# Expert scores from two extra sets of weight columns, in a one-core wavelet, linear-attention and top-1-expert kernel

## The chip, the core and the metric

The kernel runs on one core of one Trainium2 chip. The metric is device time in microseconds (us), smaller is better. Five engines work side by side and meet at semaphores: TensorE (PE, matrix products into the PSUM banks), VectorE (DVE), ScalarE (ACT), GpSimd (POOL) and SyncE (SP, which here only starts transfers).

## What is computed

The input is x, 16 samples of 750 time steps by 256 channels. The reference, cut to its core:

```
h = low_pass_stride_2(low_pass_stride_2(x))              # (16, 192, 256): 3072 tokens
n = layernorm(h)
q, k, v = relu(n @ Wqkv.T)                               # 32 heads of 8 channels
vk  = sum over tokens of [v, 1] x k                      # per head
att = (vk @ q)[:8] / (vk @ q)[8]
h2  = h + att @ Wproj.T + bias
n2  = layernorm(h2)                                      # (h2 - mean) / sqrt(var + eps)
chosen = argmax(n2 @ gate.T)                             # one of 8 experts per token
out = h2 + n2 + n2 @ expert[chosen].T
```

## The kernel before

**Two phases.** The first works on pairs of samples: a pair is 384 tokens, three tiles of 128 rows, and there are 8 pairs. The second works on tiles of 128 tokens of one expert: the rows of h2, with their rstd, shift and token number beside them, were scattered to `sorted_rows` in device memory at an expert's place, and 31 tiles are loaded from there, normalised, multiplied by the expert's weights and scattered to the output.

**Steps of the first phase.** `step(s)` overlaps three pairs on every engine. Pair s+1 is filtered (`conv`), copied to `h` by ACT (L450), measured by DVE (`stats`, L530, and `mean_var`, L536), normalised by ACT (L401) and transposed by PE (L830) into the bank pair `tr_ps`, from which ACT takes `xT_hi` (L497) and DVE the rest, `xT_lo` (L735). Pair s gets its keys and values (`keys_values`, 128x512 products, one per tile and term), its queries, the product of keys and values (L957), the block diagonal `bd` (DVE L706, L709) and the product with the queries (L1011, L1014), after which DVE divides (L554 to L560). Pair s-1 has `att` transposed (L885), split into `attT_hi` (ACT L460) and `attT_lo` (DVE L673), projected, and added to `hb` = h + bias into `row` (DVE L717, L720; `hb` is POOL's, L368), and the rows are measured. Pair s-2 has its second normalised rows `xn2` (made by ACT in the step before) transposed into the same `tr_ps` (L830), copied by ACT to `x2T` (L414), multiplied by the gate on PE (`scores`, L849); DVE chooses the expert (`choose`, L576 to L584), PE counts ranks (L865 to L870), DVE makes places (`places`, L589 to L593), and POOL scatters the rows (L357).

**Products in three terms.** Each float32 product but the scores is split into fp32r parts, hi by hi, hi by lo, lo by hi, for each half of the 256 channels: six matrix instructions (`split_product`, L837).

**Order.** Every engine runs its own list in order, written out by hand in `step`. The loop body holds steps 3 and 4 and runs twice (3 to 6); steps -1, 0, 1, 2 stand ahead of it. Behind it steps 7, 8 and 9 drain the pipeline. There are two plans on DVE: an early one, made when six pairs are ranked, gives the rows of the first 11 tiles; a late one, in pieces between tiles 1 to 7, gives the rest (`r_off`, L661), after which SP starts those loads. In POOL's queue the scatters of pairs 6 and 7 stand before and behind the store of tile 0, and the stores of tiles 1 to 30 follow (L382).

Of the kernel before, what the change touches and what calls it, by code (L numbers as in the profile page):

```python
# [5 lines left out]
F32 = mybir.dt.float32  # L6
F32R = mybir.dt.float32r
# [40 lines left out]
def audio_tower(nc, x, taps, wqkvT, wprojT, bias, gateT, wexpT, const_c, out):  # L48
# [12 lines left out]
    RANK = 448  # L61
    NG = C // GRP
# [11 lines left out]
    with ExitStack() as ctx:  # L74
# [11 lines left out]
        wqkv_hi, wqkv_lo = sb("wqkv_hi", [P, KC, 3 * C], F32R), sb("wqkv_lo", [P, KC, 3 * C], F32R)  # L86
        wproj_hi, wproj_lo = sb("wproj_hi", [P, KC, C], F32R), sb("wproj_lo", [P, KC, C], F32R)
# [4 lines left out]
        def const(name):  # L92
# [34 lines left out]
        xn2 = two("xn2_", [P, TT, C])  # L127
        x2T = two("x2T", [P, KC, TT * P])

        wqkv = [xn2[k][:, :, :].rearrange("p t c -> p (t c)") for k in range(KC)]  # L130
# [32 lines left out]
        total = conv_ps[:, 0, 0:E]  # L163
        conv_tiles = [conv_flat[:, t * C:(t + 1) * C] for t in range(TT)]
        b4, b5, b6, b7 = [ctx.enter_context(nc.psum_tensor(f"ps{i}", [P, 512], F32)) for i in range(4, 8)]
        first_tiles = [b6[:, 0:C], b6[:, C:2 * C], b5[:, 0:C]]

# [6 lines left out]
        names = """taps_loaded const_loaded bias_loaded wqkv_loaded wproj_loaded wexp_loaded margin_stored zero_ready id_start  # L174
            eps_ready kv_ones warm_rows_zero filt_ps filt_ready wqkv_hi_ready wqkv_split
            wproj_hi_ready wproj_split wexp_plus wexp_hi_ready wexp_split rank_consts
            conv_done h_ready hb_ready stats1_done var1_ready std1_ready rstd1_ready shift1_ready xn1_ready
            t1_done xT_hi_ready xT_lo_ready kv_done kv_ready q_done q0_ready q1_ready vk_done bd_ready
            vkq_done den_copied rden_ready att_ready at_done attT_hi_ready attT_lo_ready proj_done h2_ready
            stats2_done var2_ready std2_ready rstd2_ready shift2_ready xn2_ready t2_done x2T_ready  # L180
            score_done smax_ready eq_ready key_ready kmax_ready onehot_ready
# [6 lines left out]
        def run_steps(eng, step):  # L188


# [7 lines left out]
            step(NP - 1, 1, NP // 2 + 1, nxt=False)  # L198
            step(NP, 0, NP // 2 + 1, nxt=False, now=False)
            step(NP + 1, 1, NP // 2 + 2, nxt=False, now=False, prev=False)  # L200
# [37 lines left out]
        def _(sp):  # L238
# [11 lines left out]
            load(0, 0)  # L250
            for k in range(KC):
                sp.dma_start(wqkv[k], wqkvT[k * P:(k + 1) * P, :]).then_inc(S["wqkv_loaded"], 16)
# [4 lines left out]
            sp.dma_start(gate[:, :, :], gateT.rearrange("(k p) o -> p k o", p=P)).then_inc(S["wproj_loaded"], 16)  # L257
# [48 lines left out]
        def _(pool):  # L306
            nc.gpsimd.memset(warm_rows[:, :], 0.0).then_inc(S["warm_rows_zero"], 1)  # L307
# [23 lines left out]
            def step(s, a, turn, now=True, prev=True, nxt=True, old=True):  # L331
                n = 1 - a
                if old and not prev:
                    tile(0, 0, 0)
# [773 lines left out]
```

## Time and profile before

| what | value |
|---|---|
| median of 3 runs | 214.71 us (214.69 to 215.18) |
| span of the profiled execution, first to last instruction | 213.3 us |
| PE busy | 191.0 us, 90% of the span |
| DVE, ACT, POOL busy | 125.5, 112.9 and 89.1 us |

The profiled execution has no time of its own beside its span; the span is 1.4 us under the median, which is what lies around the first and last instruction. PE's busy time counts each matrix instruction from its start to its end, and these overlap, so the start-to-start distance is the price of one more. In the rows below a name like `ps` or `bank` is a PSUM bank, `out<-in` is output and inputs, and what stands in square brackets is how long the engine sat idle before the row and who ended that.

### The profile page before, as it was taken

Reading aid. Unit: us, or ns where it says so; the run is one execution under the profiler, and the core shown is the slowest. Engines: PE = TensorE matmul, PEld = TensorE weight load, DVE = VectorE, ACT = ScalarE, POOL = GpSimd, SP = SyncE. Lnnn points to the kernel's source line nnn. Section 1 sums busy time; section 2 is a strip of 40 time slices with the busy share of each in tenths; the row PEclk is TensorE's granted clock in tenths of the full one; section 3 lists DMA queues with packets and bytes.
Section 4 is the critical chain, followed back from the end, with each engine's and each line's share of the span. In section 5 each row is a group of like instructions: output and inputs, shape, how many; then the busy total and the mean of one; then the engine's idle time right before and its main releaser. Section 6 shows DMA issues by size and latency. Waiting matters only on the chain.

```text
span 213.3 us, 5300 instructions
## 1 busy us (share of the span) xinstructions
PE 191.0 (90%) x1812; PEld 151.7 (71%) x1817; DVE 125.5 (59%) x463; ACT 112.9 (53%) x233; POOL 89.1 (42%) x131
## 2 busy tenths in 40 slices
PE   7899999898999999999999998999999877988700
PEld 4346858867897896896887887887767757988600
DVE  0064176597688458448629728558676974877600
ACT  2173766529826736736645663540575635887200
POOL 8116500080281172153154046033017777777770
PEclk9999999999999999999999999999999996999975
DMA  4999991598122620810011001002613547665210
GB/s 145 380 346 339 264 348 54 184 309 255 44 78 76 223 76 24 274 53 25 0 41 33 0 25 50 3 0 78 166 33 100 148 157 220 188 182 184 93 53 0
DMA packets 22411, 28.01 MB, mean 131 GB/s; under 512 B 2479, under 2 KB 20215, under 8 KB 22136
## 3 DMA queue, kind: packets, MB, share of 16 engines
q1 hardware_dynamic: 19752, 21.43, 33.2%
q0 software_dynamic: 2640, 6.34, 8.4%
q8 instruction: 11, 0.18, 0.4%
q14 instruction: 8, 0.07, 0.1%
HBM read 20.36 MB, written 8.31 MB: 134 GB/s over the span
## 4 chain that ended last, share of the span: by engine, by line
PE 65%; DVE 12%; ACT 7%; DMA 5%; issue 4%; POOL 2%; SPq 1%; POOLq 1%; DVEq 0%; ACTq 0%
PE ps L837 33%; PE bank L813 6%; PE ps L849 5%; PE bank L830 4%; PE ps L1014 3%; DMA xb<-in_x_dram 3%; ACT xn L401 3%; PE ps L790 3%; PE ps L957 2%; DMA xb<-sorted_rows 2%; PE ps L885 2%; POOL out_dram L382 2%; DVE stats L530 2%; PE ps L1011 2%; PE ps L1029 2%
## 5 line engine op out<-in xcount | busy, mean ns | idle before, releaser
L382 POOL DMA_INDIRECT out_dram<-xb,token x31 | 30.2, 975 | 10.2 <-issue 9.0
L357 POOL DMA_INDIRECT sorted_rows<-row,pos x24 | 25.3, 1053 | 18.1 <-DVE pos L593 10.4
L368 POOL TENSOR_TENSOR hb<-h,bias_bc 128x256 f32<-128x256 f32 x24 | 16.9, 737 | 26.5 <-DVE row L720 21.1
L340 POOL TENSOR_TENSOR seen_part<-seen,onehot 128x8 bf16<-128x8 bf16 x7 | 1.4, 203 | 56.6 <-DVE onehot L584 56.6
L837 PE MATMUL ps<-wexp_hi,xT_hi 128*128 x62 | 20.8, 336 | 2.4 <-DVE xb L779 2.1
L837 PE MATMUL ps<-wqkv_hi,xT_hi 128*128 128x512 f32 x48 | 20.1, 419 | 0.0
L514 ACT ACTIVATE xn<-xb 128x256 f32<-128x256 f32 x31 | 18.4, 594 | 2.8 <-DMA xb<-sorted_rows 2.7
L837 PE MATMUL ps<-wqkv_lo,xT_hi 128*128 128x512 f32 x48 | 18.9, 395 | 0.0
L837 PE MATMUL ps<-wqkv_hi,xT_lo 128*128 128x512 f32 x48 | 18.9, 394 | 0.0
L813 PE MATMUL bank<-xb,filt 128*32 128x256 f32 x280 | 18.0, 386 | 0.4 <-DMA xb<-in_x_dram 0.4
L530 DVE BATCH_NORM_STATS2 stats<-h 128x6 f32<-128x256 f32 x24 | 8.6, 415 | 16.3 <-ACT h L450 14.0
L837 PE MATMUL ps<-wexp_hi,xT_lo 128*128 x62 | 17.9, 289 | 0.0
L837 PE MATMUL ps<-wexp_lo,xT_hi 128*128 x62 | 17.9, 288 | 0.0
L510 ACT ACTIVATE xT_hi<-ps 128x256 fp32r<-128x256 f32 x31 | 11.8, 382 | 11.0 <-PE ps L1029 10.4
L497 ACT ACTIVATE xT_hi<-bank 128x768 fp32r<-128x768 f32 x8 | 6.5, 812 | 20.7 <-PE bank L830 20.7
L401 ACT ACTIVATE xn<-row 128x256 f32<-128x256 f32 x24 | 12.7, 592 | 8.2 <-DVE row L544 8.2
L771 DVE TENSOR_TENSOR xT_lo<-ps,xT_hi 128x256 fp32r<-128x256 f32 x31 | 13.1, 424 | 6.0 <-ACT xT_hi L510 4.8
L790 PE MATMUL ps<-warm_rows 128*128 128x512 bf16 x51 | 14.8, 427 | 1.6 <-POOL warm_rows L307 1.3
L837 PEld LDWEIGHTS ps<-wexp_hi,xT_hi 128*128 128x128 f32 x62 | 12.2, 197 | 4.7 <-issue 4.4
L830 PE MATMUL bank<-consts,xn 128*128 128x128 f32 x96 | 14.4, 279 | 1.3 <-ACT xn L401 1.1
L779 DVE TENSOR_TENSOR xb<-ps,xb 128x256 f32<-128x256 f32 x31 | 13.0, 419 | 3.6 <-PE ps L837 3.5
L706 DVE TENSOR_TENSOR bd<-ps,consts 128x512 f32<-128x512 f32 x8 | 5.5, 690 | 16.1 <-PE ps L957 16.0
(153 smaller groups left out, 495.9 us busy)
## 6 DMA issues: line engine op xcount, KB each, us to landing
xb<-in_x_dram SPq DMA_DIRECT2D x16, 640.0 KB, 6.8
xb<-sorted_rows SPq DMA_DIRECT2D x31, 129.5 KB, 2.6
xb<-in_x_dram SPq DMA_DIRECT2D x8, 256.0 KB, 3.8
wexp<-in_wexpT_dram SPq DMA_DIRECT2D x2, 1024.0 KB, 7.5
sorted_rows<-zero_row SPq DMA_DIRECT2D x1, 1036.0 KB, 14.3
xn<-in_wqkvT_dram SPq DMA_DIRECT2D x2, 384.0 KB, 6.7
out_dram<-xb,token POOLq DMA_INDIRECT x31, 2.9
sorted_rows<-row,pos POOLq DMA_INDIRECT x24, 2.9
```

The lines of the kernel that those rows point to most:

```text
L357: pool.indirect_dma_start(sorted_rows, bass.IndirectOffsetOnAxis(ap=pos[a][:, t:t + 1], axis=0), row[a][:, t, :], None, bounds_check=E * R ...
L368: ins = nc.gpsimd.tensor_tensor(hb[n][:, t * C:(t + 1) * C], h[n][:, t * C:(t + 1) * C], bias_bc[:, :], ALU.add)
L382: pool.indirect_dma_start(out_rows, bass.IndirectOffsetOnAxis(ap=token[u][:, 0:1], axis=0), y[u], None, bounds_check=NTOK - 1, oob_is_err= ...
L401: nc.scalar.activation(dst[:, t, :], src(t), ACT.Identity, bias=shift(t), scale=rstd(t)).then_inc(S[ready], 1)
L514: nc.scalar.activation(sxn[v], srow[r][:, 0:C], ACT.Identity, bias=srow[r][:, SHIFT:SHIFT + 1], scale=srow[r][:, RSTD:RSTD + 1]).then_inc( ...
L530: nc.vector.bn_stats(st[:, t, :], src(t)).then_inc(S[done], 1)
L771: nc.vector.tensor_tensor(sT_lo[v], (b4, b5)[v % 2][:, 0:C].rearrange("p (k t) -> p k t", k=KC), sT_hi[v].bitcast(F32), ALU.subtract).then ...
L779: nc.vector.tensor_tensor(y[u], (b7, b6)[u % 2][:, 0:C], srow[u][:, 0:C], ALU.add).then_inc(S["y_ready"], 1)
L790: nc.tensor.matmul(bank[:, :], warm_rows[:, 0:P], warm_rows[:, :], start=True, stop=True)
L813: return nc.tensor.matmul(tiles[t][GRP * g:GRP * (g + 1), :], filt[:, 2 if further else 0 if q % NJ == 0 else 1, :], xb[a][:, q + 1 if fur ...
L830: ins = nc.tensor.transpose(dst(m)[:, t * P:(t + 1) * P], src[:, t, m * P:(m + 1) * P], ident)
L837: ins = nc.tensor.matmul(o, lhsT[l](k), rhs[r](k), start=i == 0, stop=i == len(terms) - 1)
```

## The change

A layer norm followed by the gate gives (h2 - mean) times rstd, times the gate. As rstd is positive and the same for all eight scores of a token, the largest score is that of h2 times the gate with each gate row's mean taken off (`gate_c`). And h2 = h + att times Wproj + bias, so the scores are a sum of a part from h and a part from att. The kernel after computes them so:

- `wqkv` gets 8 more columns, the centred gate. The values of a tile become a 128x264 product; its last 8 columns times `std1` are the part from h (`score_of_h`, DVE, the bias's part added). The keys become products of their own, 128x256, three tiles in `keys`.
- `wproj` gets 8 more columns, Wproj times the centred gate (`fold_gate`, six small products once, from a second copy of the projection weights, `wproj_n`). Each projection is 128x264, each tile in a bank of its own place, and `residual` adds per tile: one DVE addition for the row, one of 8 columns for the score.
- `xn2`, its transposes, `x2T` and the score products are gone. Of the second norm `second_std` on ACT and rstd and shift on DVE stay, since the second phase reads them.
- `choose` comes one step earlier: for pair s-1 in step s, behind `divide`. `mean_var` and the second rstd and shift stand behind it.
- The gate is loaded ahead of `wqkv` and centred at the start. Steps 7, 8, 9 are replaced by a list, `finish`.

```diff
+            def values(s, a, t):
+                bank = (b7, b4, b5)[t]
...
+                elif not (isinstance(s, int) and s == 0):
+                    pe.wait_ge(S["attT_lo_ready"], KC * (s - 1) + t)
+                split_product(bank[:, 0:CE], [lambda k, x=x: x[:, k, t * P:(t + 1) * P] for x in (xT_hi[a], xT_lo[a])],
+                              [lambda k, w=w: w[:, k, 2 * C:] for w in (wqkv_hi, wqkv_lo)]).then_inc(S["v_done"], 1)
+            def score_of_h(s, a, t):
+                dve.wait_ge(S["v_ready"], TT * s + t + 1)
+                nc.vector.scalar_tensor_tensor(score_h[a][:, t, :], (b7, b4, b5)[t][:, C:CE], std1[a][:, t:t + 1],
+                                               score_bias[:, :], ALU.mult, ALU.add).then_inc(S["score_h_ready"], 1)
...
+                for t, ps in enumerate(proj_tiles):
+                    dve.wait_ge(S["proj_done"], TT * p + t + 1)
+                    nc.vector.tensor_tensor(row[b][:, t, 0:C], ps[:, 0:C], hb[b][:, t * C:(t + 1) * C], ALU.add).then_inc(S["h2_ready"], 1)
+                    nc.vector.tensor_tensor(score[b][:, t * E:(t + 1) * E], ps[:, C:], score_h[b][:, t, :], ALU.add).then_inc(S["score_ready"], 1)
...
                 if now:
+                    divide(s, a)
+                if prev:
+                    choose(s - 1, n)
+                    mean_var(stats2[n], mv2[n], s, "stats2_done", "var2_ready")
+                    second_rstd_shift(s - 1, n)
```

On VectorE, from the residual rows of a loop step to the first instruction of the next step. Before:

```order
L717 TENSOR_TENSOR row<-ps,hb 128x2x256
L720 TENSOR_TENSOR row<-ps,hb 128x256
L530 BN_STATS stats_0<-row 128x6 x3
L533 REGISTER_ALU
L536 BN_AGGR mv_0<-stats_0 128x2 x3
L735 TENSOR_TENSOR xT_lo<-bank,xT_hi 128x768
L542 RECIPROCAL row<-std_0 128x3
L544 SCALAR_TENSOR_TENSOR row<-mv_0,row 128x3
L553 REGISTER_ALU
L554 TENSOR_SCALAR den<-ps 128x32
```

The same place after, up to the second rstd and shift:

```order
L570 BN_STATS stats_0<-row 128x6 x3
L798 TENSOR_TENSOR xT_lo<-bank,xT_hi 128x768
L594 TENSOR_SCALAR den<-ps 128x32 x3
L597 RECIPROCAL rden<-den 128x32 x3
L600 TENSOR_TENSOR att<-ps,rden 128x256 x3
L616 TENSOR_REDUCE smax<-score 128x3
L618 TENSOR_TENSOR key<-score,smax 128x24
L620 TENSOR_TENSOR key<-key,consts 128x24
L622 TENSOR_REDUCE kmax<-key 128x3
L624 TENSOR_TENSOR onehot<-key,kmax 128x24
L576 BN_AGGR mv_0<-stats_0 128x2 x3
L582 RECIPROCAL row<-std_0 128x3
```

The measure of the rows (`mv`) stood ahead of `xT_lo` and the division and now stands behind both and behind the choice.

On ScalarE, from the copy of `xT_hi` over the step's end to the standard deviation of the next pair. Before:

```order
L497 ACTIVATE xT_hi<-bank 128x768
L406 ACTIVATE std_0<-mv_0,eps_t 128x3
L401 ACTIVATE xn_0<-row 128x256 x3
L443 REGISTER_ALU
L445 REGISTER_ALU
L450 ACTIVATE h<-bank 128x768
L414 ACTIVATE x2T<-bank 128x768
```

After:

```order
L519 ACTIVATE xT_hi<-bank 128x768
L437 ACTIVATE std_0<-mv_0,eps_t 128x3
L484 REGISTER_ALU
L486 REGISTER_ALU
L491 ACTIVATE h<-bank 128x768
L469 ACTIVATE attT_hi<-ps 128x384 x2
```

Behind `std` there were three norms `xn` of the rows and, in the next step, the copy `x2T`; all four are gone, and `std`, which waits for `mv`, now stands directly ahead of the copy `h` of the next step. In every step two evacuations `kv` (a tile of values, two tiles of keys) now stand ahead of the norm of pair s+1.

On VectorE at the end of the first phase, around tile 0 (`token` and `xb` are its result). Before, from the last place of pair 6:

```order
L593 CAST pos<-pos_sum 128x3
L771 TENSOR_TENSOR xT_lo<-ps,xT_hi 128x2x128 x3
L777 TENSOR_TENSOR token<-xb,skip 128x1
L779 TENSOR_TENSOR xb<-ps,xb 128x256
L576 TENSOR_REDUCE smax<-ps 128x3
L578 TENSOR_TENSOR key<-ps,smax 128x24
L580 TENSOR_TENSOR key<-key,consts 128x24
L582 TENSOR_REDUCE kmax<-key 128x3
```

After, from the measure of pair 7's rows to the first instruction of the late plan:

```order
L576 BN_AGGR mv_1<-stats_1 128x2 x3
L864 TENSOR_TENSOR xT_lo<-ps,xT_hi 128x2x128
L582 RECIPROCAL row<-std_1 128x3
L584 SCALAR_TENSOR_TENSOR row<-mv_1,row 128x3
L629 TENSOR_TENSOR place<-bank,onehot 128x24
L631 TENSOR_REDUCE pos_sum<-place 128x3
L633 CAST pos<-pos_sum 128x3
L864 TENSOR_TENSOR xT_lo<-ps,xT_hi 128x2x128 x2
L870 TENSOR_TENSOR token<-xb,skip 128x1
L872 TENSOR_TENSOR xb<-ps,xb 128x256
L656 TENSOR_SCALAR last_row<-bank 128x8
```

Before, tile 0 was finished ahead of pair 7's choice and places; now the choice, the measure and the places of pair 7 all stand ahead of tiles -1 and 0, and the late plan (`last_row`) directly behind tile 0.

## Rows read from the trace of the kernel before

**Rows 1.** Windows: us, busy PE, PEld, DVE, ACT, POOL, PE clock, DMA share, GB/s

```profile
46.90:63.96 17.06, 15.94 (x165) 13.06 (x158) 12.80 (x40) 11.40 (x22) 7.05 (x10) 1.00 0.40 127
97.97:114.96 16.99, 16.99 (x191) 14.07 (x194) 10.41 (x41) 9.84 (x20) 5.92 (x11) 1.00 0.07 23
178.00:181.40 3.40, 3.40 (x19) 3.40 (x18) 1.41 (x5) 1.36 (x4) 2.26 (x3) 0.50 0.63 194
```

**Rows 2.** Chain that ended last, a loop step: start us, us, what

```profile
83.28 0.80 PE bank L830 x6
84.09 1.40 PE ps L837 x6
...
86.14 1.24 PE ps L849 x12
87.38 2.89 PE ps L837 x12
```

**Rows 3.** Timeline of TensorE, same step: start us, us, instruction, shapes, count

```profile
87.55 0.39 PE L837 MATMUL ps<-wqkv_lo,xT_hi 128*128 128x512 f32 x1
...
89.88 0.39 PE L837 MATMUL ps<-wqkv_hi,xT_lo 128*128 128x512 f32 x1
...
92.50 0.69 PE L957 MATMUL ps<-kv 128*32 128x66 f32 x48
...
93.35 0.28 PE L837 MATMUL ps<-wproj_lo,attT_hi 128*128 128x256 f32 x1
...
95.21 0.28 PE L837 MATMUL ps<-wproj_hi,attT_lo 128*128 128x256 f32 x1
```

**Rows 4.** Timeline of VectorE, same step

```profile
81.57 0.42 DVE L554 TENSOR_SCALAR den<-ps 128x32 f32<-128x32 f32 x3
...
82.59 1.02 DVE L560 TENSOR_TENSOR att<-ps,rden 128x256 f32<-128x256 f32 x3
84.28 1.08 DVE L530 BATCH_NORM_STATS2 stats<-h 128x6 f32<-128x256 f32 x3 [0.67 <-ACT h L450]
85.46 0.32 DVE L536 BATCH_NORM_AGGREGATE mv<-stats 128x2 f32<-128x6 f32 x3
86.37 1.02 DVE L673 TENSOR_TENSOR attT_lo<-ps,attT_hi 128x384 fp32r<-128x384 f32 x2 [0.60 <-ACT attT_hi L460]
...
87.59 0.17 DVE L576 TENSOR_REDUCE smax<-ps 128x3 f32<-128x24 f32 x1
...
88.44 0.18 DVE L584 TENSOR_TENSOR onehot<-key,kmax 128x24 bf16<-128x24 f32 x1
...
96.00 1.08 DVE L530 BATCH_NORM_STATS2 stats<-row 128x6 f32<-128x256 f32 x3
...
97.41 0.92 DVE L735 TENSOR_TENSOR xT_lo<-bank,xT_hi 128x768 fp32r<-128x768 f32 x1
```

**Rows 5.** Timeline of ScalarE, same step

```profile
83.43 0.81 ACT L450 ACTIVATE h<-bank 128x768 f32<-128x768 f32 x1 [0.18 <-PE bank L813]
...
87.71 1.59 ACT L401 ACTIVATE xn<-h,shift,rstd 128x256 f32<-128x256 f32 x3 [0.80 <-DVE shift L544]
...
89.68 0.36 ACT L429 ACTIVATE kv<-ps 128x256 f32<-128x256 f32 x1
...
90.73 0.60 ACT L433 ACTIVATE kv<-ps 128x512 f32<-128x512 f32 x1
91.56 0.49 ACT L492 ACTIVATE qT<-ps 128x384 f32<-128x384 f32 x1 [0.24 <-PE ps L837]
...
97.53 0.30 ACT L406 ACTIVATE std<-mv,eps_t 128x3 f32<-128x3 f32 x1 [0.53 <-DVE mv L536]
```

**Rows 6.** Timeline of GpSimd, its last 37 calls: first and last

```profile
160.53 1.06 POOL L357 DMA_INDIRECT sorted_rows<-row,pos  x1 [0.69 <-POOL row L350]
...
207.53 0.98 POOL L382 DMA_INDIRECT out_dram<-xb,token  x1 [0.30 <-issue]
```

**Rows 7.** Chain that ended last, end of the late plan

```profile
171.64 0.28 DVE r_off L661
```

More of the change, by code:

```diff
@@ L126, in audio_tower @@
         row = two("row", [P, TT, ROW])
-        xn2 = two("xn2_", [P, TT, C])
-        x2T = two("x2T", [P, KC, TT * P])
-        wqkv = [xn2[k][:, :, :].rearrange("p t c -> p (t c)") for k in range(KC)]
+        score_h = two("score_h", [P, TT, E])
+        score = two("score", [P, TT * E])
+        wqkv = [sb(f"wqkv_in{k}", [P, 3 * C])[:, :] for k in range(KC)]
         wproj = att[1][:, 0:KC, :]
@@ L453, in step @@
                     for k in range(KC):
[L454 to L456 removed]
+                        nc.scalar.activation(wqkv_hi[:, k, 0:3 * C], wqkv[k], ACT.Copy).then_inc(S["wqkv_hi_ready"], 1)
+                    act.wait_ge(S["gate_centred"], 1)
+                    nc.scalar.activation(wqkv_hi[:, :, 3 * C:], gate_c[:, :, :], ACT.Copy).then_inc(S["gate_hi_ready"], 1)
@@ L697, in step @@
+                if now and not (isinstance(s, int) and s == 0):
+                    score_of_h(s, a, 0)
+                if old:
+                    places(s - 2, a)
                 if isinstance(s, int) and s in (1, 2):
@@ L723, in step @@
-                if now and not nxt:
-                    divide(s, a)
-                    plan_early_weights()
-                if prev:
-                    mean_var(stats2[n], mv2[n], s, "stats2_done", "var2_ready")
+                    if not (isinstance(s, int) and s == 0):
+                        score_of_h(s, a, 1)
+                        score_of_h(s, a, 2)
+                    else:
+                        for t in range(TT):
+                            dve.wait_ge(S["v_ready"], t + 1)
+                            nc.vector.tensor_scalar(score_h[a][:, t, :], (b7, b4, b5)[t][:, C:CE], std1[a][:, t:t + 1], None, ALU.mult).then_inc(S["score_h_ready"], 1)
@@ L739, in step @@
-                if prev and (nxt or not now):
-                    second_rstd_shift(s - 1, n)
-                if old and not now:
-                    if not prev:
-                        tile(-1, 7, -1)
-                        tile(0, 0, 0)
-                    choose(s, a)
-                    places(s, a)
-                    if prev:
-                        tile(-2, 6, -1)
-                if now and nxt:
-                    divide(s, a)
+                    nc.vector.tensor_tensor(wproj_lo[:, :, 0:C], wproj, wproj_hi[:, :, 0:C].bitcast(F32), ALU.subtract).then_inc(S["wproj_split"], 1)
@@ L838, in split_product @@
                 return ins
-            def second_norm_flip(s, a):
-                flip(lambda m: tr_ps[:, m, :], xn2[a], "xn2_ready", TT * (s - 2)).then_inc(S["t2_done"], 1)
-            def scores(s, a):
-                pe.wait_ge(S["x2T_ready"], s - 1)
-                for t in range(TT):
-                    for k in range(KC):
-                        ins = nc.tensor.matmul(b6[:, t * E:(t + 1) * E], x2T[a][:, k, t * P:(t + 1) * P], gate[:, k, :],
-                                               start=k == 0, stop=k == KC - 1)
-                ins.then_inc(S["score_done"], 1)
```

600 lines of the change are left out of this document (350 added, 250 removed).

## The prediction

> **What bounds the kernel now.** I read the page's busy shares first (PE 90%), then the windows by loop step, then the chain of waits, then one step's timeline on each engine. In the windows the reader is to see that in a loop step PE is busy for all of 16.99 us at the full clock (1.00), while DVE has 10.4, ACT 9.8 and POOL 5.9 us of work [rows 1]. The chain of that step runs through PE alone, row after row [rows 2]. From one key-values product to the next (its start is called K here) it is 17.0 us, and this repeats four times in the loop. So in the loop PE's work is the time, and the others have slack. The end is another regime: the last 37 calls of POOL (6 scatters of rows, 31 stores) follow at 1.28 us each, from 160.53 to 208.5, with only 0.8 us of extra gaps, at the stores of tiles 9 to 11 [rows 6]. Those three wait for tiles whose load waits for the late plan [rows 7].
>
> **PE's part of the loop.** Six transposes of `xn2` (0.80) and twelve score instructions (1.24) go: 2.04 us [rows 2]. Keys and values were 18 instructions of 512 columns and become 18 of 256 and 18 of 264. Ten distances from 87.55 to 89.88 give 0.233 us for 512 columns, sixteen from 93.35 to 95.21 give 0.116 for 256 [rows 3], so the price is by the column, 0.45 ns, and cutting in two is free; 264 columns are 0.120. After: 18 x 0.116 + 18 x 0.120 + two more changes of product at 0.09 = 4.43 us, against 1.40 + 2.89 = 4.29 before [rows 2]: +0.14. The projection gets 8 columns in 18 instructions: +0.07. PE's step is 16.99 - 2.04 + 0.21 = 15.2 us.
>
> The nearest row against free cutting: twelve score instructions of 8 columns took 1.24, 0.103 each, which is their weights' load and not their columns. At 0.116 the 256-wide ones stand just above it. The price of cutting so lies between 0 and 18 x 0.103 = 1.85 us per step; I take 0, since the 256-wide rows show it directly. The Trainium skill, TensorE: Matmul & The Clock Gate, section Back-to-back issue gap, gives a sustained 81 ns per matmul at 128 columns and 131 at 512; on a line between them 256 is 98, an estimate, and 36 x 98 - 18 x 131 ns would add 1.2 us per step. The trace's 0.233 and 0.116 disagree with that, in level and in slope.
>
> **The ring of DVE and ACT.** With 1.8 us less on PE the slack of the others is used up, and two things moved onto one path: `choose` (five dependent operations) and `mean_var` now stand behind `divide`, and ACT's second `std`, which waits for them, stands ahead of the copy `h`. Behind that copy wait the measure of h, `attT_lo`, and for `attT_lo` the values of tile 1 on PE. I walk it from K = 92.50 to the next K, with start-to-start times, so overlaps of about 0.1 are taken out:
>
> - K to the measure of the rows: 96.00 - 92.50 = 3.50 [rows 3, 4], +0.07 for wider projections: 3.57
> - measure of the rows 1.02, `xT_lo` 0.84: 5.43 [rows 4]
> - divide, 81.57 to 83.61 less overlap, 1.96: 7.39; choose, 87.59 to 88.62 less overlap, 0.95: 8.34; aggregate 0.36: 8.70 [rows 4]
> - `std` on ACT, 0.30 with its handover less overlap, 0.24: 8.94; copy `h` until the measure starts, 83.43 to 84.28, 0.85: 9.79 [rows 4, 5]
> - measure of h and aggregate, until the next instruction can start, 1.41: 11.20; both `attT_lo`, rstd and shift until the norm starts, 86.37 to 87.71, 1.34: 12.54 [rows 4, 5]
> - three norms 1.49: 14.03; then keys of tile 2 and values of tiles 1 and 2: 89.68 to 91.33 is 1.65, less 0.22 as the last is half as wide, less 0.1 overlap: 15.36; first queries 0.49 and handover 0.1: 15.95 [rows 5].
>
> At that moment PE may start the next K. PE itself, held at values of tile 1 (`attT_lo` of half 0 at 11.7, when keys end at 11.4), would be there at 15.6. So the step is bound by this ring: 16.0 us, not 15.2. With no overlap taken out it is 16.5; if ACT and DVE overlap better, PE's 15.2 is the floor. The gain is 1.0 us for each of the four loop steps: -4.2 (bounds -2.0 and -7.2). POOL stays aside: its scatter and `hb` need 5.9 us of the step [rows 1]; the six small additions of scores lie in DVE's waits for the projections, where it idles 0.55 us per tile pair, and cost nothing as long as these waits are there (else 0.1 each).
>
> **Start.** The gate (8 KB) is loaded ahead of `wqkv`, which costs SP one issue of about 0.5 us, and DVE takes the mean off before it measures h. The two small products follow three warm-ups, at about 11.4 us, where the measure started at 11.14: +0.6, on the path. In step 0 the six fold products (0.65, by the score rows) stand ahead of the transposes, and four small operations (0.1 to 0.2 each) ahead of divide, which was followed by PE at once: +0.7. In step 1 two evacuations more stand ahead of the norms: +0.4. Sum +1.7 (bounds +0.8 and +3.5; the gate's landing took 8.5 us from its old place, which would add 1 to 1.5). Step 2 gives as much back: PE waited there 1.07 us for `xn2`, which is gone, and its conv-to-K was 13.3 us; by the walk, with two weight copies on ACT (1.0 us each, one of them on the path) it is 11.6: -1.7. At K of step 2 the two kernels are level.
>
> **Step 7 and the end.** Step 7 has no conv and no pair to normalise; K to K was 16.8 us with seven warm-ups, and is now: division to 6.8, values 0.8, keys 2.2, transposes 0.7, `attT_lo` at 11.35, values and queries 3.6: 15.1. -1.7 (bounds -2.5 and -0.5).
> Counted from K of step 7, division ends at 6.8, `choose` of pair 6 at 7.8, `attT_lo` at 9.0, the last projection at 11.5, and its rows are added at 12.5; pair 7 is chosen at 13.6, where it was at 20.3. But measure 1.1, aggregate 0.35, a tile's `xT_lo`, rstd, shift and places now stand ahead of tile 0 and the late plan: places end at 16.35, tile 0's result is there at 17.5, and the plan starts at 17.5, where it was at 21.1: 3.6 us earlier. `r_off` (171.64) and the load of tile 11 [rows 7] move by that. POOL: scatter of pair 6 starts at 12.0 and ends at 15.9, out of the crowded row; tile 0's store goes at 18.0, where it was at 21.2. So POOL's row moves by 3.2, its 0.8 us of gaps shrink, and the late loads by 3.6: I take -3.7 (bounds -2.0 and -5.5).
>
> **Sum.** 0 at step 2, -4.2, -1.7, -3.7: -9.6 us on the 213.3 us span, 203.7; with the 1.4 us by which the median stood above the span, **205.1 us**.
>
> **Rivals.**
> 1. *The ring is hidden, PE stays the bound.* For it: ACT and DVE have 7 us of idle time in a step [rows 1]. Against it: the walk. 15.2 us per step gives another -3.0: 202.1.
> 2. *The ring is as long as the old step.* For it: every handover I took at 0.04 to 0.1, and fourteen of them; POOL's `hb` runs beside divide, and once (46.14) a small DVE operation took 1.71 us beside a POOL addition. At 17.0 us the loop gives nothing: 209.3.
> 3. *Matrix instructions have a fixed price besides columns* (the skill's rule above is of this kind). At 0.103 for each of 18 more, PE's step is 17.05 and steps 0 to 7 gain nothing: 211. Against it: the 256-wide distances [rows 3].
> 4. *The end keeps its length*, because the projection-to-tile stretch leaves PE idle, the clock falls, and early tiles come slower. For it: the clock was 0.50 from 178.0 to 181.4 [rows 1], where PE had been waiting. It costs up to 3.4/2 = 1.7 us in tiles, and with late loads not earlier, the whole 3.7: 207 to 209.
> 5. *Slower: the clock halves in the steps.* PE now stops in each step, at values of tile 1 and ahead of K. One stretch like that of 178.0 to 181.4 costs 3.4/2 = 1.7 us; in every of eight steps 13.6, against 9.6 gained: 219. It decides from six steps on. Against it: PE stopped 1.07 us in the window 46.90 to 63.96, and the clock stayed 1.00 [rows 1].
>
> **How the numbers follow.** Forecast (ring of 15.6 to 16.4 us) 0.50; rival 1 0.14; rival 2 0.14; rival 3 0.03; rival 4 0.13; rival 5 0.04; 0.02 for a start or an end so late that nothing is gained. The range takes in rivals 1, 2 and 4 and the bounds of start and end: 201.5 to 209.8. A measurement of this kernel tells about 0.3% (0.6 us) from no change. All cases but rival 5 and the last are faster by more than that: 0.93; within 0.01; slower 0.06.
>
> **What would show each step.** Loop windows of 16.0 us with PE busy for 15.2; PE waiting for `attT_lo` (0.3 to 0.9 us) and for the first `qT` (0.3 us) in each; `h` waiting for `std`, not for conv; matrix instructions of 264 columns at 0.120; first h measure at 11.7; K of step 2 at the old 58.5 and of step 7 near 137.4; tile 0's store near 155.4; POOL's last calls at 1.28 us without a gap, the last one near 198. The prediction is wrong if the loop step is under 15.5 or over 16.6, or if the last store comes less than 2 us earlier counted from K of step 7.

## The result, and the profile after

The changed kernel took **206.47 us** (206.27 to 206.93, 4 runs) beside 214.94 for the kernel before in the same job (214.69 to 215.18, 4 runs): a ratio of 0.9622, 95% interval 0.9596 to 0.9647. Forecast were 205.1 us and a range of 201.5 to 209.8. Its profiled execution took 206.3 us, with a span of 204.5.

Where the 8.8 us of the span came from, by K (the start of the key-values product; line 957 before, 1008 after). Below, "step 2" is the stretch from K of step 1 to K of step 2, "step 7" that from K of step 6 to K of step 7, and the loop steps are the four between:

| stretch | before | after | difference | forecast |
|---|---|---|---|---|
| start to K of step 2 | 58.48 | 58.59 | +0.1 | 0 |
| K of step 2 to K of step 6 (four steps) | 67.99 | 64.21 | -3.8 | -4.2 |
| K of step 6 to K of step 7 | 16.82 | 15.48 | -1.3 | -1.7 |
| K of step 7 to the span's end | 70.01 | 66.22 | -3.8 | -3.7 |
| from the span to the median of the runs | 1.4 | 2.0 | +0.6 | 0 |

First the page's line of busy time, for the changed kernel, then the windows from K to K of steps 3 to 7 and on to the first store (columns as in [rows 1]):

```profile
PE 175.6 (86%) x1809; PEld 146.8 (72%) x1810; DVE 129.8 (63%) x524; ACT 94.4 (46%) x211; POOL 88.9 (43%) x132
```

```profile
58.59:74.65 16.06, 15.64 (x186) 13.43 (x187) 12.03 (x50) 7.46 (x18) 7.24 (x11) 1.00 0.38 124
...
90.58:106.79 16.21, 15.69 (x186) 13.41 (x187) 11.19 (x47) 7.46 (x18) 5.88 (x11) 1.00 0.08 26
...
122.80:138.28 15.48, 13.40 (x151) 12.36 (x151) 11.41 (x51) 5.20 (x12) 6.74 (x12) 1.00 0.09 34
138.28:156.47 18.19, 14.82 (x149) 11.10 (x149) 15.57 (x75) 6.17 (x15) 5.06 (x10) 0.95 0.32 96
```

The loop step is 15.9 to 16.2 us where [rows 1] has 16.99. By its busy share PE still looks like the bound (15.7 of 16.2), and it isn't: the chain of one step, which in [rows 2] ran through PE alone, now leaves PE after the projection and comes back to it only for the next K:

```profile
90.58 0.79 PE ps L1008 x40
91.36 2.41 PE ps L931 x18
...
94.30 1.04 DVE stats L570 x3
95.34 0.91 DVE xT_lo L798
...
97.23 0.94 DVE att L600 x3
...
99.03 0.32 DVE mv L576 x3
99.38 0.04 ACT std L437
...
99.79 0.82 ACT h L491
...
102.06 0.97 DVE attT_lo L713 x2
...
106.26 0.39 ACT qT L474
...
106.79 0.22 PE ps L1008
```

The two rows of ScalarE's timeline that carry it, and VectorE's row behind them. In [rows 5] `h` waited for the convolution on PE; here `std` waits 4.11 us for `mv`, the last operation of VectorE's row behind `divide`, and `h` comes right behind it:

```profile
99.38 0.30 ACT L437 ACTIVATE std<-mv,eps_t 128x3 f32<-128x3 f32 x1 [4.11 <-DVE mv L576]
99.79 0.81 ACT L491 ACTIVATE h<-bank 128x768 f32<-128x768 f32 x1
```

```profile
100.63 1.08 DVE L570 BATCH_NORM_STATS2 stats<-h 128x6 f32<-128x256 f32 x3 [0.55 <-ACT h L491]
```

Three rows of the table of PE's own waits over the whole span, those of the loop steps and of step 7 (what it waited for: us in total, times, longest):

```profile
PE ps L931 <- DVE attT_lo L713: 2.4, 5, 1.0
PE ps L931 <- DVE att L600: 1.4, 1, 1.4
PE ps L1008 <- ACT qT L474: 1.0, 3, 0.6
```

At the end GpSimd's row answers to [rows 6]. It is 34 calls now, from the store of tile 0 to the last store; the gap between calls is 0.30 us, and nowhere over 0.35:

```profile
156.47 0.97 POOL L412 DMA_INDIRECT out_dram<-xb,token  x1 [2.53 <-DVE xb L872]
157.74 0.98 POOL L368 DMA_INDIRECT sorted_rows<-row,pos  x1 [0.31 <-issue]
...
198.70 0.97 POOL L412 DMA_INDIRECT out_dram<-xb,token  x1 [0.30 <-issue]
```

From the first to the last of these rows it is 42.23 us, 33 times 1.28. So the end of the kernel follows from the moment at which the first store can go.

### The profile page after: what moved, and what is told of

It is laid out like the page before. It is cut to its first block, busy times and chain, and to the rows that moved or that the text cites. A ratio compares the mean times of both kernels' runs of the same rounds, so it can differ in the third digit from the quotient of the medians.

```text
span 204.5 us, 5344 instructions
## 1 busy us (share of the span) xinstructions
PE 175.6 (86%) x1809; PEld 146.8 (72%) x1810; DVE 129.8 (63%) x524; ACT 94.4 (46%) x211; POOL 88.9 (43%) x132
## 4 chain that ended last, share of the span: by engine, by line
DVE 32%; PE 31%; ACT 13%; DMA 8%; issue 8%; POOL 2%; SPq 1%; POOLq 1%; ACTq 0%; DVEq 0%
PE ps L931 21%; DVE stats L570 7%; DMA xb<-sorted_rows 4%; DVE att L600 3%; DVE attT_lo L713 3%; DVE xT_lo L798 3%; ACT xn L432 3%; DMA xb<-in_x_dram 3%; DVE rden L597 3%; PE ps L1008 2%; POOL out_dram L412 2%; DVE mv L576 2%; ACT h L491 2%; DVE row L742 2%; DMA sorted_rows<-row,pos 1%
## 5 line engine op out<-in xcount | busy, mean ns | idle before, releaser
L931 PE MATMUL ps<-wqkv_hi,xT_hi 128*128 128x264 f32 (+1 forms) x80 | 24.6, 307 | 4.1 <-DVE attT_lo L713 2.4
L931 PE MATMUL ps<-wqkv_lo,xT_hi 128*128 128x264 f32 (+1 forms) x80 | 22.6, 282 | 0.0
L931 PE MATMUL ps<-wqkv_hi,xT_lo 128*128 128x264 f32 (+1 forms) x80 | 22.6, 282 | 0.0
L931 PEld LDWEIGHTS ps<-wqkv_hi,xT_hi 128*128 128x128 f32 x80 | 15.0, 188 | 8.1 <-DVE attT_lo L713 3.7
L907 PE MATMUL bank<-xb,filt 128*32 128x256 f32 x280 | 17.3, 382 | 1.6 <-DMA xb<-in_x_dram 1.6
L931 PE MATMUL ps<-wexp_hi,xT_lo 128*128 x62 | 18.2, 294 | 0.0
L1156 PE MATMUL ps<-consts,xn 128*128 128x128 f32 x62 | 12.7, 291 | 4.5 <-DVE xT_lo L864 1.9
L931 PEld LDWEIGHTS ps<-wqkv_lo,xT_hi 128*128 128x128 f32 x80 | 15.1, 188 | 0.0
L931 PEld LDWEIGHTS ps<-wqkv_hi,xT_lo 128*128 128x128 f32 x80 | 15.0, 188 | 0.0
L437 ACT ACTIVATE std<-mv,eps_t 128x3 f32<-128x3 f32 x8 | 2.4, 296 | 27.1 <-DVE mv L576 27.1
L907 PEld LDWEIGHTS bank<-xb,filt 128*32 128x32 f32 x280 | 9.0, 109 | 7.8 <-issue 1.7
L931 PE MATMUL ps<-wproj_hi,attT_hi 128*128 128x264 f32 x48 | 14.5, 303 | 0.1
```

What stands on the lines that cost most here:

```text
L907: return nc.tensor.matmul(tiles[t][GRP * g:GRP * (g + 1), :], filt[:, 2 if further else 0 if q % NJ == 0 else 1, :], xb[a][:, q + 1 if fur ...
L931: ins = nc.tensor.matmul(o, lhsT[l](k), rhs[r](k), start=i == 0, stop=i == len(terms) - 1)
L1156: ins = nc.tensor.transpose((b4, b5)[v % 2][:, m * P:(m + 1) * P], sxn[v][:, m * P:(m + 1) * P], ident)
```

## The experiments

Two theories were to be told apart. **Ring**: the loop step is set by the row of VectorE and ScalarE operations in which `choose`, the second aggregate and the second `std` stand ahead of `h`. **Rival**: PE's row of matrix instructions sets it, as its busy time suggests, or a fixed price for each of them. All kernels with the times, each beside the kernel before on the same chip (214.6 to 214.9 us in each job). The loop step is that from K of step 4 to 5, and "end" runs from K of step 7 to the start of the last store, in the profiled execution:

| kernel | us | ratio to before (95%) | loop step | end |
|---|---|---|---|---|
| changed | 206.47 | 0.9622 (0.9596 to 0.9647) | 16.21 | 60.4 |
| std moved | 203.36 | 0.946 (0.9432 to 0.9489) | 15.26 | 61.4 |
| choose moved | 203.38 | 0.9475 (0.9444 to 0.9506) | 15.26 | 61.0 |
| work in the ring | 211.74 | 0.9842 (0.9819 to 0.9866) | 17.20 | 60.9 |
| same work in the gap | 207.15 | 0.966 (0.9631 to 0.969) | 16.24 | 60.4 |
| products on PE | 207.10 | 0.9648 (0.9615 to 0.968) | 16.27 | 60.9 |
| std moved, products on PE | 204.53 | 0.9517 (0.949 to 0.9544) | 15.71 | 61.0 |
| before, products cut | 215.48 | 1.0033 (1.0008 to 1.0059) | 17.01 | 64.6 |
| scatter first | 206.78 | 0.9623 (0.9592 to 0.9653) | 16.24 | 60.3 |
| scatter first, plan earlier | 206.23 | 0.9596 (0.9562 to 0.963) | 16.25 | 59.4 |
| products in the start | 208.35 | 0.971 (0.9667 to 0.9754) | 16.23 | 61.3 |
| std moved, scatter first, plan earlier | 201.26 | 0.938 (0.9349 to 0.9411) | 15.26 | 59.4 |
| the same with more products at the end | 201.62 | 0.9406 (0.9373 to 0.9439) | 15.27 | 59.4 |

The start differs by up to 1 us between profiled executions (K of step 0 at 25.7 to 26.8), so steps are compared by their own length.

**1. The second std out of the ring.**

```diff
 # ScalarE, step
                 if prev:
                     attention_hi(s - 1, n)
+                if old:
+                    second_std(s - 2, a)
...
-                if prev:
-                    second_std(s - 1, n)
...
 # VectorE, step
+                if old:                           # behind the first rstd_shift
+                    second_rstd_shift(s - 2, a)
...
-                    second_rstd_shift(s - 1, n)
...
```

> The changed kernel with one thing moved: ScalarE's second standard deviation of a step no longer stands ahead of the next step's h but behind the copies of the attention's transposes, and VectorE's second reciprocal and shift follow behind the first ones; choose and the second mean and variance stay where they are. Nothing is left out. The ring theory (loop steps last 16.0 us because VectorE's divide, choose and second mean, ScalarE's second std and h, and VectorE's statistics follow one another): std (0.30) and its hand-over (0.1) leave the ring and h, which ended at 100.60 in the step of 90.58 to 106.79, starts as soon as the convolution is there (98.5) and ends beside choose; statistics start about 1.2 us earlier, and the step then lasts what the matrix products last, 15.2 to 15.5 us. That is -0.5 to -0.8 us on four loop steps and on step 2: 2 to 4 us, so 202.5 to 204.5 beside 206.5. The rival (the loop is bound by the matrix instructions alone, which are busy for 15.6 of a step's 15.9 us): no change beyond 0.5 us.

203.36 us, 3.1 less than the changed kernel. The windows from K to K, and the same operations as above on ScalarE and VectorE:

```profile
73.10:88.36 15.26, 15.26 (x188) 13.34 (x187) 11.08 (x47) 7.55 (x17) 5.91 (x11) 1.00 0.40 132
88.36:103.62 15.26, 15.26 (x187) 13.34 (x186) 11.17 (x47) 7.50 (x17) 5.89 (x11) 1.00 0.08 27
```

```profile
96.36 0.81 ACT L491 ACTIVATE h<-bank 128x768 f32<-128x768 f32 x1 [3.41 <-PE bank L910]
97.50 0.87 ACT L469 ACTIVATE attT_hi<-ps 128x384 fp32r<-128x384 f32 x2 [0.33 <-PE ps L988]
98.26 0.30 ACT L437 ACTIVATE std<-mv,eps_t 128x3 f32<-128x3 f32 x1
```

```profile
95.77 0.17 DVE L617 TENSOR_REDUCE smax<-score 128x3 f32<-128x24 f32 x1
...
97.28 1.08 DVE L571 BATCH_NORM_STATS2 stats<-h 128x6 f32<-128x256 f32 x3 [0.27 <-ACT h L491]
```

`h` waits for the convolution again, as it did in the kernel before, and runs beside `choose`. From the start of `choose` to the measure of h it was 100.63 - 98.08 = 2.55 us, and is 97.28 - 95.77 = 1.51. PE is busy for the whole of the step: the same instructions that were busy for 15.69 us in the step of 16.21 fit into 15.26, so that busy time was not a measure of PE's work. The loop steps are 0.67 to 0.95 us shorter and step 2 is 1.08 shorter, 4.3 us in all from K of step 0 to K of step 7; 0.9 of that is lost again between K of step 7 and the last store (end of experiment 7).

**2. Choose out of the ring instead.**

```diff
                 if prev:
-                    choose(s - 1, n)
                     mean_var(stats2[n], mv2[n], s, "stats2_done", "var2_ready")
...
+                if old:
+                    choose(s - 2, a)              # behind the first rstd_shift of the next step
...
```

> The changed kernel with VectorE's five operations of choose moved out of the ring, from behind divide to behind the first reciprocal and shift of the next step; the second mean, variance and ScalarE's second std stay ahead of h. Nothing is left out. Ring theory: second mean, std and h come 0.95 us earlier (the five operations from 98.08 to 99.11), so the ring is 15.0 to 15.1 us and the step lasts what TensorE's row lasts, 15.26 us as in the run with std moved, or up to 0.2 more where the ranks now wait for choose: loop steps 15.3 to 15.5, 203.3 to 204.5. Rival (what cost time was ScalarE's wait for the second variance, whatever stands ahead of it, not VectorE's work in the ring): less than a third of it, 205.5 or more.

203.38 us with the same steps, 15.26 to 15.27 in three of four (15.51 in the first). So moving either of the two, `std` from its place ahead of `h` or the five small operations, gives the whole gain: what would go beyond it is taken up by PE's row.

**3. The same work in two places.**

```diff
+                if old:                           # behind divide, ahead of choose
+                    for t in range(TT):
+                        nc.vector.bn_stats(spare[:, t, :], row[n][:, t, 0:C])
...
+                    if old:                       # the other kernel: ahead of block_diagonal
+                        for t in range(TT):
+                            nc.vector.bn_stats(spare[:, t, :], row[a][:, t, 0:C])
                     block_diagonal(s, a)
```

> The changed kernel with three more row statistics of 128x256 (1.08 us of VectorE a step, as the group of the second statistics shows), written to a spare tile that nobody reads, between divide and choose in steps 2 to 6. Nothing is left out. Ring theory: all of it stands in the ring, +1.0 us on each of five steps, 5.0 to 5.4 us in all, 211.5 to 212. Rival (TensorE's row bounds the loop and VectorE's row has slack, as it is busy for 11.2 of a step's 16 us): a part of it is hidden, less than 2.5 us in all.

> The same three statistics (1.08 us of VectorE in steps 2 to 6), put where VectorE stands idle: behind the third score product of h and ahead of the block diagonal, where it waited 1.47 us for the key-value product. Nothing is left out. Ring theory: at most 0.3 us in all, 206.3 to 206.8, since only the place in the ring costs. Rival in which VectorE's total work counts: 5 us as in the run with the work behind divide.

The three statistics (1.08 us) made each loop step 0.95 to 0.99 us longer behind `divide`, and step 7 0.42: 4.3 us by the steps. In the gap ahead of the block diagonal it cost 0.33 us in one loop step and at most 0.07 in the three others. VectorE is busy for the same time in both (12.2 us), PE for 15.9 and 15.7; windows of the same step in the first and in the second kernel:

```profile
93.12:110.32 17.20, 15.94 (x186) 13.47 (x187) 12.18 (x50) 7.48 (x18) 5.89 (x11) 1.00 0.07 24
```

```profile
91.31:107.55 16.24, 15.74 (x187) 13.45 (x188) 12.19 (x52) 7.50 (x18) 5.91 (x11) 1.00 0.08 26
```

The medians stand 5.3 and 0.7 us above the changed kernel's, more than the steps alone, and the second more than the 0.3 us expected. The rest lies ahead of K of step 0 (0.6 and 0.3 us) and, in the first, behind K of step 7 (0.5).

**4. Work on PE, with the long ring and with the short one.**

```diff
                     keys(s, a)
+                    if old:
+                        warm_up(2, tr_ps[:, 0, :])
                     values(s, a, 1)
```

> The changed kernel with two more matrix products of 512 columns in bfloat16 (0.233 us each, as the warm-up products of the start show) between the key products and the second value product of steps 2 to 6, where TensorE waited for the low half of the attention's transpose (0.38 us in step 5, 2.4 us in five waits). Nothing is left out. Ring theory: they fall into that wait, 0 to +0.2 us a step, at most 1.0 us in all. Rival (TensorE's work alone bounds the loop): +0.47 on each of five steps, +2.3 us, 208.8.

> The kernel with the second standard deviation moved behind the attention's copies (203.4 us, steps of 15.26 us) and the two extra products of 512 columns in bfloat16 of the run before (0.47 us a step in steps 2 to 6), at the same place. Nothing is left out. Theory: with the ring shorter, TensorE's own row bounds the steps, so that the same work which cost 0.05 us a step in the changed kernel now costs 0.47 us on each of five steps: +1.9 to +2.4 us, 205.3 to 205.8, steps of 15.7. Rival (both rows still have slack and something else bounds the steps): under 1 us.

With the long ring the two products added 0.01, 0.10, 0.06 and 0.00 us to the four loop steps. With `std` moved, the same two products in the same place added 0.42, 0.46, 0.45 and 0.46:

```profile
73.20:88.92 15.72, 15.72 (x190) 13.59 (x189) 11.02 (x47) 7.66 (x17) 5.94 (x11) 1.00 0.41 128
```

So the bound of the changed kernel's step is the ring, PE's row lies 0.8 us under it, and it becomes the bound as soon as the ring is shorter. The total of the second was missed: 1.2 us instead of 1.9 to 2.4. The steps with the products are step 2 and the four loop steps; step 2 took 0.01 us of them (PE had waited 0.38 us there for `attT_lo`, and its K follows ScalarE's `qT`, in whose queue the copies of expert weights stand), the loop 1.8, and in the profiled executions the stretch up to K of step 0 and the one behind K of step 7 were each about 0.36 us shorter than without the products, for no reason that the traces show.

**5. The price of cutting a product.** In the kernel before, and nothing else:

```diff
-                split_product(bank[:, :], [lambda k, x=x: x[:, k, t * P:(t + 1) * P] for x in (xT_hi[a], xT_lo[a])],
-                              [lambda k, w=w: w[:, k, C:] for w in (wqkv_hi, wqkv_lo)]).then_inc(S["kv_done"], 1)
+                for half in range(2):
+                    ins = split_product(bank[:, half * C:(half + 1) * C], [lambda k, x=x: x[:, k, t * P:(t + 1) * P] for x in (xT_hi[a], xT_lo[a])],
+                                        [lambda k, w=w: w[:, k, (1 + half) * C:(2 + half) * C] for w in (wqkv_hi, wqkv_lo)])
+                ins.then_inc(S["kv_done"], 1)
```

> The kernel before with one thing changed: the key-and-value product of each tile, six matrix instructions of 512 columns, is cut into twelve of 256 columns into the two halves of the same bank, in all eight steps. Nothing is left out, and no other instruction moves. Price by column, cutting free (rows of before: 0.233 us for 512 columns; of the changed kernel: 0.116 for 256): 36 x 0.116 - 18 x 0.233 = 0.0 us a step, so 214.7 to 215.7, at most +0.1 us a step. Rival (a fixed price for each matrix instruction; by the rule in the Trainium skill's page TensorE: Matmul & The Clock Gate, section Back-to-back issue gap, an estimate of some 1.2 us a step as given in the prediction): 8 x 1.2 us, near 224.

The first and the last of the 24 instructions of tiles 1 and 2, which were 12 in [rows 2]:

```profile
87.46 0.36 PE L837 MATMUL ps<-wqkv_hi,xT_hi 128*128 128x256 f32 x1
87.66 0.28 PE L837 MATMUL ps<-wqkv_lo,xT_hi 128*128 128x256 f32 x1
...
90.23 0.28 PE L837 MATMUL ps<-wqkv_hi,xT_lo 128*128 128x256 f32 x1
90.35 0.19 PE L867 MATMUL bank<-onehot,before 128*128 128x24 bf16 x1
```

From the first to what follows the last it is 2.89 us, as it was 2.89 in [rows 2] for half as many. Loop steps are 17.01 to 17.02 instead of 16.98 to 17.03. The kernel is 0.3% slower (1.0033, 1.0008 to 1.0059), 0.6 us; from K of step 1 to K of step 7 the trace shows 0.2 of it (103.68 us, 103.49 before), and the four loop steps together 0.07. By the sustained figures of the Trainium skill, TensorE: Matmul & The Clock Gate, section Back-to-back issue gap, it would have been 1.2 us a step, an estimate, and no run here agrees. The same section's formula for an isolated gap at the full clock (columns over 2.4, and 2.5 ns) gives 0.05 us a step for the 18 cuts, an estimate, which this run bears out in kind, and 109 ns for 256 columns where the rows have 117.

**6. What the start costs.**

```diff
                     fold_gate()
+                    warm_up(5, conv_ps[:, 0, :])
```

> The changed kernel with five more matrix products of 512 columns in bfloat16 (1.17 us) behind the folding of the gate in the first step, ahead of the transposes. Nothing is left out. It asks whether what the start of the change costs (the key-value product of step 1 came 1.6 us later, that of step 2 only 0.1) is taken up by a wait in step 2, as the prediction has it, or passes through while step 2 gets shorter by a gain of its own. Taken up: the product of step 2 stays near 33.0 us behind that of step 0 (58.59 - 25.84 = 32.75), the time near 206.5. Passes through: both it and the end come 0.8 to 1.2 us later, 207.3 to 207.7.

K of step 0 to K of step 2 was 33.77 us instead of 32.75, and the steps behind it are unchanged. So a delay in the start passes through whole. The expectation put a wait in step 2 down to the prediction; the prediction's own reason was a saving in step 2, and that is what the trace has (below). The time rose by 1.9 us where 0.8 to 1.2 was expected; 0.85 of it lies behind K of step 7, by what stands at the end of experiment 7.

**7. The end.** First GpSimd's last three scatter calls ahead of the store of tile 0; then also the late plan one tile earlier.

```diff
                 scatter(LAST - 1, 0)
-                tile(0, 0, 0)
                 scatter(LAST, 1)
+                tile(0, 0, 0)
```

> The changed kernel with GpSimd's last three scatter calls ahead of the store of tile 0 instead of behind it. Nothing is left out. Theory (after the last step GpSimd's row of calls of 1.28 us each, without gaps, sets the end): the three calls start when the places are there (154.57) instead of the row's start at 156.47 behind the first result, the same 34 calls end 1.7 to 1.9 us earlier, 204.5 to 204.9. Rival (the expert tiles or the late loads set the end, GpSimd only follows them): no change, 206.3 to 206.8.

The expectation of 204.5 to 204.9 us was missed, there is no gain: 206.78 us, a ratio to the kernel before of 0.9623 beside the changed kernel's 0.9622. The row started earlier (17.05 us behind K of step 7, where it had been 18.19) and got two gaps:

```profile
155.95 0.98 POOL L368 DMA_INDIRECT sorted_rows<-row,pos  x1 [1.46 <-DVE pos L633]
...
171.90 0.97 POOL L412 DMA_INDIRECT out_dram<-xb,token  x1 [0.89 <-DVE xb L872]
173.60 0.97 POOL L412 DMA_INDIRECT out_dram<-xb,token  x1 [0.73 <-issue]
```

These are the stores of tiles 9 and 10, and their results came late because tile 11, the first of the late load, did. That load waits for the scatter, which was 2.4 us earlier, and for the offsets, which weren't (24.57 us behind K of step 7, 24.53 in the changed kernel); VectorE and ScalarE in the same kernel:

```profile
163.47 0.18 DVE L701 CAST r_off<-row_from 128x20 int32<-128x20 f32 x1
```

```profile
167.21 0.60 ACT L553 ACTIVATE xn<-xb 128x256 f32<-128x256 f32 x1 [2.19 <-DMA xb<-sorted_rows]
```

```diff
                 if isinstance(j, int) and j == 1:
                     plan_ends(TILES - EARLY, begin[:, :], HALF, 2)
-                if isinstance(j, int) and j == 2:
                     plan_jumps(begin[:, :])
-                if isinstance(j, int) and j == 3:
+                if isinstance(j, int) and j == 2:
                     plan_rows(TILES - EARLY)
...
```

> The changed kernel with the last three scatter calls ahead of the store of tile 0 and the late plan one tile earlier; the second standard deviation stays ahead of h. Nothing is left out. Theory (two rows meet at the end: GpSimd's calls and the late load behind the plan): 0.8 to 1.3 us less than the changed kernel's 206.5, where the scatter calls alone gave nothing (206.8): from the last key-value product to the last store 59.1 to 59.6 us instead of 60.4. Rival: 60.4 as before.

The offsets came 24.20 us behind K of step 7 and ScalarE's first row on tile 11 at 28.06 (28.31 with the scatter calls alone). The gaps are gone but for 0.15 us, and from K of step 7 to the last store it is 59.36 us, 1.06 less. The plan one tile earlier without the scatter calls was not run; in the changed kernel there was no gap for it to close. The time fell by less than that, to 206.23 us, inside its uncertainty: K of step 0 stood 0.9 us later in the profiled execution. So the end is shown by the trace, and the time of this kernel alone doesn't settle it. The three moves together do:

> The changed kernel with three things moved: the second standard deviation behind the attention's copies (as in the run of 203.4 us), GpSimd's last three scatter calls ahead of the store of tile 0, and the late plan of VectorE one tile earlier (ends and jumps at tile 1, rows at 2, late ends at 3, offsets at 4, skips at 5). Nothing is left out. Theory: as the run with the scatter calls first alone gained nothing because its ninth and tenth results came 0.6 and 0.4 us late behind the late load, and that load waits for the offsets (24.6 us after the last key-value product) as well as for the scatter, both have to move; then GpSimd's row starts 1.1 us earlier and keeps its gaps of nothing: 202.0 to 202.6 beside 203.4. Rival (the load is late for its own reasons, SP's fetch and the queue): 203.2 to 203.6.

**201.26 us**, 6.2% less than the kernel before (0.938, 0.9349 to 0.9411) and 2.1 us less than with `std` moved alone. It is the fastest kernel here, and faster than the 202.0 to 202.6 expected; from K of step 7 to the last store it gained 2.0 us on the kernel with `std` moved (59.38 beside 61.36), more than the 1.1 by which the expectation had the row start earlier. GpSimd's row in it:

```profile
151.43 0.97 POOL L368 DMA_INDIRECT sorted_rows<-row,pos  x1 [1.45 <-DVE pos L634]
...
155.26 0.97 POOL L412 DMA_INDIRECT out_dram<-xb,token  x1 [0.30 <-issue]
```

The end varies by 1 us among kernels that leave it alone, and the traces show two parts of it. One is gaps at the stores of tiles 9 to 11: 0.65 us in the kernel with work in the ring, 0.44 with `std` moved, 0.36 with products in the start, 0.04 or less in the others. The other is the moment of the first store: 18.1 to 18.2 us behind K of step 7 in three of them (changed, and the two with work on VectorE) and 18.7 to 18.8 in five others. In the trace of the changed kernel the granted clock falls to 0.50, 1.2 GHz, in that place; windows of 1.5 us, 14.5 to 19 us behind K of step 7:

```profile
152.78:154.28 1.50, 0.50 (x5) 0.54 (x6) 1.27 (x9) 0.53 (x3) 0.97 (x1) 1.00 0.25 88
154.28:155.78 1.50, 1.42 (x8) 0.79 (x6) 1.45 (x8) 0.86 (x3) 0.00 (x0) 0.59 0.25 88
155.78:157.28 1.50, 1.44 (x6) 1.44 (x7) 1.31 (x7) 0.82 (x2) 0.81 (x1) 0.50 0.07 9
```

Ahead of it PE had been busy for 1.5 of 4.5 us (149.78 to 154.28). The last run keeps PE at work there in the fastest kernel:

```diff
+                warm_up(4, conv_ps[:, 1, :])
                 pe.wait_ge(S["h2_ready"], TT * NP)
...
                 totals(1)
+                warm_up(4, conv_ps[:, 1, :])
                 tile(-1, 7, -1)
```

> The kernel with the three moves (201.3 us) and eight more matrix products of 512 columns in bfloat16 that only keep TensorE at work: four ahead of its wait for the last pair's rows (1.07 us idle there) and four behind the totals, ahead of its wait for the first tile's low half (1.45 us idle). Nothing is left out. In the kernel without them the granted clock was 0.50 from 17.5 to 19.0 us behind the last key-value product. Theory (the idle stretches bring the clock down, and the clock makes the first tiles later): the clock stays 1.00 there. As GpSimd's row has its three scatter calls first, its start does not move, but the ninth and tenth results come up to 0.5 us earlier: 200.9 to 201.3, which may be less than can be told. Rival (the clock falls whatever TensorE does there): clock 0.50 as before, 201.3. Either way this says whether the low clock costs time at the end: if it stays at 1.00 and the time is the same, it does not.

```profile
150.52:152.02 1.50, 0.99 (x8) 0.59 (x6) 1.44 (x8) 1.11 (x4) 0.40 (x1) 1.00 0.25 88
152.02:153.52 1.50, 1.48 (x12) 1.48 (x13) 1.36 (x6) 0.81 (x3) 1.20 (x2) 1.00 0.31 88
```

The clock stayed at 1.00 and the time did not fall: 201.62 us, with 59.37 us from K of step 7 to the last store beside 59.38. In that kernel the row starts with the scatter calls, which wait for the places and not for PE, so there the low clock costs nothing.

In the kernels whose row starts with the store of tile 0 the traces tie the half microsecond between 18.2 and 18.7 to the clock. In the three with 18.1 to 18.2 it fell 16 to 17 us behind K of step 7, when most or all of tile 0's products were done, and `xb` found them ready. In the five with 18.7 to 18.8 it fell at 13.5 to 15.5, tile 0's products ran at the low clock (0.215 us from one of 256 columns to the next, 0.12 in the changed kernel), and `xb` waited 0.37 or 0.38 us for them; with `std` moved:

```profile
150.24:151.74 1.50, 1.50 (x10) 1.43 (x9) 1.09 (x6) 0.87 (x2) 0.00 (x0) 0.50 0.25 88
```

```profile
151.65 0.42 DVE L875 TENSOR_TENSOR xb<-ps,xb 128x256 f32<-128x256 f32 x1 [0.37 <-PE ps L934]
```

No run keeps the clock up in such a kernel, so this is read from traces and not tried. Why it falls earlier in some kernels than in others, and why the gaps differ, stays open.

## Why the prediction was right, and where it was off

- **PE's step.** Forecast 15.2 us by rows of 512, 256 and 8 columns. With the ring out of the way it is 15.26, and PE is busy for all of it (experiments 1 and 2). In the changed kernel it is busy for 15.6 to 15.7, where the prediction looked for 15.2. Cutting costs next to nothing (experiment 5). Rival 1 (PE stays the bound) falls, as PE takes 0.47 us more work at 0.0 to 0.1; rival 3 (a fixed price for each instruction, a PE step of 17.05) falls by the 15.26 and by experiment 5.
- **The ring.** Forecast 15.95, measured 16.06, 15.93, 16.21 and 16.01. The walk, laid on the step of 90.58: measure of the rows at 3.68 (forecast 3.57), divide 5.59 (5.43), choose 7.50 (7.39), aggregate 8.45 (8.34), `std` 8.80 (8.70), measure of h 10.05 (9.79), `attT_lo` 11.46 (11.20), norm 12.76 (12.54), first queries 15.58 (15.36), next K 16.21 (15.95). The error in this step is 0.26 (0.11 or less in the three others), and 0.17 of it lies between the starts of `std` and `h` (0.41, forecast 0.24), where the chain shows small register instructions on ScalarE's queue. The four steps before were 67.99 us and are 64.21: -3.8 for -4.2. Rival 2 (the ring as long as the old step) was off by its whole microsecond.
- **The waits.** PE waited for `attT_lo` five times (2.4 us), for `qT` three times (1.0 us) where I had it in every step; `h` followed `std`.
- **The start.** K of step 1 came 1.58 us later, forecast 1.7, by terms that were each off. The measure of h moved by 0.23 us (forecast 0.6). The fold products took 1.33 us on PE, from their start to the next row (26.51 to 27.84), where the forecast had 0.65: I counted six at 0.103, but the row from which I took the price shows twelve for six products of the program, as each product of two float32 operands appears as two. Six such products are 1.24 by that row. What was too little there was too much elsewhere, so that the sum came within 0.12 us is luck.
- **Step 2.** Forecast to save 1.7 us, and so to bring K of step 2 level; it went from 18.68 to 17.21, 1.47. Experiment 6 shows that this is its own saving: a further delay of 1.0 us wasn't taken up.
- **Step 7.** Forecast 15.1, measured 15.48. The mis-sized term is the end of division: PE waited 1.41 us for it and began the first values 7.09 us behind K (129.89), not at 6.8. Of the rest, the wait for `attT_lo` ended at 11.70 (134.50, forecast 11.35), and from there to the next K it was 3.8 us as forecast.
- **The end.** -3.8 for -3.7. The first store came at K + 18.2 (forecast 18.0), the plan began at 17.3 (17.5), the offsets at 24.5, the places ended at 16.3 (16.35), the scatter of pair 6 began at 12.1 (12.0). Rival 4 (the clock falls and the end keeps its length) had its cause right, the clock fell to 0.50, and its effect wrong: from K of step 7 to the last store it is 60.4 us where it was 64.2. Rival 5 (the clock halves in the steps) is refuted by 1.00 in every window of a step.
- **Around the span.** The forecast added 1.4 us to the span, the median before less the span of one execution. That is not what lies around the first and last instruction. In every execution for which both are listed, of either kernel, the time is 1.8 to 1.9 us over the span (the changed kernel 206.29 with 204.5, the kernel before 214.88 with 213.1). By that measure the 213.3 us belonged to an execution slower than the median, and the term was 0.4 too small; the other 0.2 is that the median run of the changed kernel was slower than its profiled one.

The miss of 1.4 us in the total is the sum of these remainders: 0.4 in the loop, 0.4 in step 7, 0.1 in start and step 2, -0.1 in the end, and 0.6 between the span and the median of the runs.

## What to carry to other kernels

When the bounding engine is relieved, walk the longest loop of dependences through the others from start to start, handovers included, before taking the saved work as the gain: here 1.8 us less on PE gave 1.0. An engine that is busy for 97% of a step need not bound it; a small extra piece of work on it, or on the suspected ring, tells in one run, and the same piece in a gap is the control. An operation whose result is needed a step later (here the second `std`) must not stand on a queue ahead of one that the loop waits for: moving it gave back 3.1 us for nothing. And where two rows meet at one end, moving one of them alone can give nothing (the scatter calls here); that isn't evidence that it doesn't matter.

## What the runs showed of the hardware that was not expected

- GpSimd's indirect calls, scatters of rows and stores alike, follow at 1.28 us when nothing holds them up: 33 in a row took 42.23 us.
- A product of two float32 operands that weren't split counts as two instructions in the trace: 12 for six products of 8 columns, 1.24 us in the scores before and 1.33 in the fold of the changed kernel, from the first to what follows the last.
- Twelve instructions of 512 columns and twenty-four of 256 took the same 2.89 us.
- In the changed kernel the granted clock fell to 0.50 after PE had been busy for 1.5 of 4.5 us; in the fastest kernel it stayed at 1.00 when eight products of 512 columns were added in that place. At 0.50 products of 256 columns followed at 0.215 us, at 1.00 at 0.12.
